# Rows fetched by a transposing transfer in the expert loop, and a front and tail with eleven front units

### What is the reference?

```python
h = _layernorm(x) * (1 + ca) + sa
x = x + ga * _L0_attn_ref(h, A_real, A_imag, B, C)     # diagonal complex recurrence over 256 steps
h = _layernorm(x) * (1 + cb) + sb
x = x + gb * _L0_ffn_ref(h, ...)
...
shared = mean over 2 experts of gelu(xf @ sW1 + sb1) @ sW2 + sb2
gates = xf @ rW + rb
topk_vals, topk_idx = jax.lax.top_k(gates, 2)
w = softmax(topk_vals), put at the chosen experts
moe = sum over experts of w * (gelu(xf @ W1 + b1) @ W2 + b2)
return shared + moe
```

### What was edited?

In the loop SyncE issues two transfers per tile: one that transposes the row halves from DRAM straight into the layout that the first layer reads, and a small one for number and weight. The transposes on TensorE and both copies on VectorE are gone, with their semaphores. Outside the loop: eleven units instead of nine lie in the front steps, from step 9 on in two banks; five units instead of eight lie behind the loop, as a job of their own. Of the six result pieces VectorE adds one and TensorE five (before, four and two). The result table is laid out so that a partition's pieces are contiguous. Several memsets move from VectorE to GpSimd, and one copy of the output bias to ScalarE.

```diff
-JOBS = [(g, UNITS_G * g, UNITS_G * (g + 1)) for g in range(NG)]
+BEHIND = 5
+JOBS = ([(g, UNITS_G * g, UNITS_G * (g + 1)) for g in range(NG - 1)]
+        + [(NG - 1, UNITS_G * (NG - 1), UNITS - BEHIND), (NG - 1, UNITS - BEHIND, UNITS)])
...
-UNITS_TO = [0, 0, 0, 0, 0, 0, 1, 2, 3, 5, 7, 9]
+UNITS_TO = [0, 0, 0, 0, 0, 1, 2, 3, 5, 7, 9, 11]
...
-DVE_SUMS = 4
+DVE_SUMS = 1
...
         def hidden_of(u):
-            return psU0 if u < FRONT_UNITS or u % 2 == 0 else psU1
+            return psU0 if u < ONE_BANK or u % 2 == 0 else psU1
...
                 if from_tile(t, k, UNROLL):
-                    sp.wait_ge(r_num, t + (k + 1 - UNROLL))
-                sp.dma_start(xg[:, n, :], rows_dram[bass.ds(first_rows[k], P), :]).then_inc(s_xg[n], 16)
+                    sp.wait_ge(r_up, t + (k + 1 - UNROLL))
+                    sp.wait_ge(s_tag[n], uses(t, k))
+                sp.dma_start_transpose(xgT[:, n, :, :], rows_dram.bitcast(F16)[bass.ds(first_rows[k], P), 0:2 * D]).then_inc(s_xgT[n], 16)
+                sp.dma_start(tags[:, bass.ds(t + k, 1), :], rows_dram[bass.ds(first_rows[k], P), NUMBER:WEIGHT + 1]).then_inc(s_tag[n], 16)
...
-            bv = back_dram.rearrange("(i p k) d -> p i k d", p=P, k=TOPK)
+            bv = back_dram.rearrange("(p i k) d -> p i k d", p=P, k=TOPK)
...
+            def bias_high():
+                act.wait_ge(s_small, 48)
+                s.activation(b2h[:], b2_raw[:], ACT.Copy, scale=low_sb[:, 0:1]).then_inc(b2h_done, 1)
...
             def bias_halves():
-                v.memset(b2s[:], 0.0)
-                step(ts(b2_raw[:], b2_raw[:], WSCALE, None, ALU.mult))
-                step(v.tensor_copy(b2h[:], b2_raw[:]))
-                stt(b2s[0:2, :], b2h[:], low_sb[:, 0:1], b2_raw[:], ALU.mult, ALU.add).then_inc(b2_done, 1)
+                dve.wait_ge(b2h_done, 1)
+                stt(b2s[0:2, :], b2_raw[:], WSCALE, b2h[:], ALU.mult, ALU.subtract).then_inc(b2_done, 1)
...
-            def copy_turned(t, k):
-                n = k % UNROLL
-                dve.wait_ge(r_turned, t + (k + 1))
-                if from_tile(t, k, UNROLL):
-                    dve.wait_ge(r_up, t + (k + 1 - UNROLL))
-                v.tensor_copy(xgT[:, n, :, :], routedT[n % 2][:, 0:2 * P].rearrange("p (k t) -> p k t", k=2)).then_inc(r_xgT, 1)
-
-                v.tensor_copy(tags[:, bass.ds(t + k, 1), :], xg[:, n, NUMBER:WEIGHT + 1]).then_inc(r_num, 1)
...
             for n, (start, end) in enumerate(PIECES):
                 i = slice(start, end)
+                if n == 1:
+                    shared_base(len(JOBS) - 1)
                 if start == GT * (NG - 1):
-                    shared_base(len(JOBS) - 1)
                     dve.wait_ge(base_done, len(JOBS))
...
-            def turn_rows(t, k):
-                n = k % UNROLL
-                pe.wait_ge(s_xg[n], uses(t, k) + 16)
-                if from_tile(t, k, 2):
-                    pe.wait_ge(r_xgT, t + (k - 1))
-                for half in range(2):
-                    last = tr(routedT[n % 2][:, P * half:P * half + P], xg[:].bitcast(F16)[:, n, D * half:D * half + D], ident16[:])
-                last.then_inc(r_turned, 1)
-
             def first_layer(t, k):
                 n = k % UNROLL
-                pe.wait_ge(r_xgT, t + (k + 1))
+                pe.wait_ge(s_xgT[n], uses(t, k) + 16)
                 pe.wait_ge(r_first, t + (k + 1))
```

More of the change, by code:

```diff
@@ L59 @@
 SKIP = 1000000
+BIAS_AT = 20
+SECOND_BANK_FROM = 9
 SENT_AT = {7: (0, 1), 8: (1, 4), 9: (4, 6), 10: (6, 7)}
@@ L151, in program @@
         sh = sb("sh", [P, GT, D])
-        xg, xgT = sb("xg", [P, UNROLL, ROW], I32), sb("xgT", [P, UNROLL, 2, P], F16)
+        xgT = sb("xgT", [P, UNROLL, 2, P], F16)
         tags, to_row = sb("tags", [P, ENTRIES, 2], I32), sb("to_row", [P, UNROLL], I32)
@@ L170, in program @@
         routedU = [psU0, psU1, psT1, psV]
-        routedT = [b[:].bitcast(F16) for b in (psT2, psA)]
         routedY = [psY, psG]
@@ L180, in program @@
         dve_done, pool_done = sem("dve_done"), sem("pool_done")
-        const_done, cast_done = sem("const_done"), sem("cast_done")
+        set_first, const_done, cast_done = sem("set_first"), sem("const_done"), sem("cast_done")
         tanhc_done, silu_done, mods_done, mod_copied, mod8_done, ca_done = (
@@ L193, in program @@
         lo_late = sem("lo_late")
-        whi_done, wlo_done, b2_done = sem("whi_done"), sem("wlo_done"), sem("b2_done")
+        whi_done, wlo_done, b2h_done, b2_done = sem("whi_done"), sem("wlo_done"), sem("b2h_done"), sem("b2_done")
         swhi_done, swlo_done, rw_done = sem("swhi_done"), sem("swlo_done"), sem("rw_done")
@@ L202, in program @@
         s_sent, s_zero = sem("s_sent"), sem("s_zero")
-        s_xg = [sem(f"s_xg{n}") for n in range(UNROLL)]
+        s_tag = [sem(f"s_tag{n}") for n in range(UNROLL)]
+        s_xgT = [sem(f"s_xgT{n}") for n in range(UNROLL)]
         s_yg = [sem(f"s_yg{n}") for n in range(UNROLL)]
-        r_turned, r_num, r_xgT, r_up, r_act, r_down, r_y, r_row, r_seen, r_first, r_bias, r_second = (
-            sem(n) for n in ("r_turned", "r_num", "r_xgT", "r_up", "r_act", "r_down", "r_y", "r_row", "r_seen",
+        r_up, r_act, r_down, r_y, r_row, r_seen, r_first, r_bias, r_second = (
+            sem(n) for n in ("r_up", "r_act", "r_down", "r_y", "r_row", "r_seen",
                              "r_first", "r_bias", "r_second"))
@@ L223, in program @@
         FRONT_UNITS = UNITS_TO[-1]
+        ONE_BANK = UNITS_TO[SECOND_BANK_FROM - 1]
         def hidden_of(u):
-            return psU0 if u < FRONT_UNITS or u % 2 == 0 else psU1
+            return psU0 if u < ONE_BANK or u % 2 == 0 else psU1
         def before_in_bank(u):
-            return u - 1 if u <= FRONT_UNITS else u - 2 if u > FRONT_UNITS + 1 else None
+            return next((w for w in range(u - 1, -1, -1) if hidden_of(w) is hidden_of(u)), None)
         def low_of(b):
@@ L350, in _ @@
             step(g.memset(half_pow[:, 1:], -0.5))
+            g.memset(turn[:, 0, 0:1], 1.0)
+            g.memset(turn[:, 1, 0:1], 0.0)
+            g.memset(mv2[:, :, 2], EPS).then_inc(set_first, 1)
             pool.wait_ge(m2_done, 1)
@@ L357, in _ @@
             g.memset(ones8[:], 1.0)
+            g.memset(rb_h[:], 0.0)
+            g.memset(rb_l[:], 0.0)
+            g.memset(b2s[:], 0.0)
+            g.memset(expert_i[:, 0:ENTRIES + 2:ENTRIES + 1], 0)
             g.memset(empty[:, 0:D], 0)
@@ L437, in take_numbers @@
                     pool.wait_ge(s_yg[n], uses(t, k))
-                pool.wait_ge(r_num, t + (k + 1))
+                pool.wait_ge(s_tag[n], uses(t, k) + 16)
                 g.tensor_copy(to_row[:, n:n + 1], tags[:, bass.ds(t + k, 1), 0]).then_inc(r_row, 1)
@@ L579, in _ @@
                     ratio(PARTS - 1)
+                if u == BIAS_AT:
+                    bias_high()
                 if (j := job_behind(u, OUT_LAG)) is not None:
@@ L606, in result @@
                     act.wait_ge(s_yg[n], uses(t, k))
-                act.wait_ge(r_num, t + (k + 1))
+                act.wait_ge(s_tag[n], uses(t, k) + 16)
                 s.activation(yg[:, n, :], routedY[n % 2][:, 0:D], ACT.Copy,
@@ L692, in _ @@
             condition()
-            v.memset(mv2[:, :, 2], EPS)
             for i in range(QT):
@@ L697, in _ @@
             dve.wait_ge(mod_pow, 1)
-            v.memset(turn[:, 0, 0:1], 1.0)
-            v.memset(turn[:, 1, 0:1], 0.0)
+            dve.wait_ge(set_first, 1)
             tt(turn[:, 0, 1:2], ar, rmod, ALU.mult)
@@ L851, in tiles @@
                 step(ts(tile_f[:, 1, :], tile_f[:, 1, :], float(NE * RG), None, ALU.min))
-                v.memset(expert_i[:, 0:ENTRIES + 2:ENTRIES + 1], 0)
                 v.tensor_copy(expert_i[:, 1:ENTRIES + 1], tile_f[:, 0, :])
@@ L890, in small_halves @@
                 ts(p_("rW"), p_("rW"), WSCALE, None, ALU.mult)
-                v.memset(rb_h[:], 0.0)
-                v.memset(rb_l[:], 0.0)
+                dve.wait_ge(const_done, 1)
                 step(ts(rb_sb[:], rb_sb[:], WSCALE, None, ALU.mult))
@@ L976, in routed @@
                     take_first(t, k + 1, experts[k + 2])
-                    copy_turned(t, k + 1)
                 if isinstance(t, int) and t + k == 0:
@@ L988, in _ @@
                 shared_base(j)
-            copy_turned(0, 0)
             tile_steps(dve, routed, experts_from)
@@ L1088, in up @@
                     pe.wait_ge(swlo_done, NS)
-                if u == FRONT_UNITS + 1:
+                if hidden_of(u) is psU1 and before_in_bank(u) is None:
                     pe.wait_ge(scan_done, BATCH)
@@ L1219, in routed @@
             def routed(t, k, _):
-                if inside(t, k + 1):
-                    turn_rows(t, k + 1)
                 if inside(t, k):
@@ L1226, in routed @@
                     second_layer(t, k - 2)
-            turn_rows(0, 0)
             shared_back(len(JOBS) - 2)
@@ L1257 @@
```

(4 more changed lines are left out.)

### What does the profiler show before the change?

One profiled execution on the slowest core, in us unless ns is written; L12 is line 12 of the kernel. 1 busy time (PEld: TensorE's weight loads), 2 busy tenths in 40 slices (PEclk: granted clock), 3 DMA queues, 4 the chain that ended last, 5 costly groups with the idle time before them and its releaser, 6 DMA issues.

```text
span 194.8 us, 5159 instructions
## 1 busy us (share of the span) xinstructions
PE 155.6 (80%) x1373; PEld 120.3 (62%) x1373; DVE 134.3 (69%) x587; ACT 118.9 (61%) x317; POOL 114.3 (59%) x158
## 2 busy tenths in 40 slices
PE   0540766754959899999829999999999999989970
PEld 0420645644635435444329999999999999964440
DVE  2999999999773537857409758768677767610675
ACT  3156266763745659864406778878878888855410
POOL 0525378773488777778700587778778777771000
PEclk9999999997888999999987999999999999999998
DMA  5946893010012231133121222222222222001972
GB/s 183 334 183 173 290 394 113 8 53 27 29 57 83 68 100 56 55 104 103 41 68 44 70 73 74 68 76 68 77 63 63 70 68 57 27 22 12 321 227 89
DMA packets 22408, 19.91 MB, mean 102 GB/s; under 512 B 3038, under 2 KB 18666, under 8 KB 22394
## 3 DMA queue, kind: packets, MB, share of 16 engines
q1 hardware_dynamic: 19680, 14.75, 25.0%
q0 software_dynamic: 2272, 4.24, 6.8%
q10 hardware_dynamic: 442, 0.76, 1.2%
HBM read 12.80 MB, written 6.34 MB: 98 GB/s over the span
## 4 chain that ended last, share of the span: by engine, by line
PE 37%; DVE 23%; POOL 16%; issue 12%; DMA 9%; ACT 1%; SPq 1%; POOLq 0%; DVEq 0%
POOL expert_rows L401 15%; PE psY L1216 10%; PE psG L1216 9%; DMA w_raw<-expert_results 3%; DVE gs L784 2%; PE psU L1202 2%; PE psU L1203 2%; PE psU L1201 2%; DVE xh L793 2%; DVE gs L776 2%; DMA expert_results<-results,to_row 2%; DVE stats L663 2%; DMA fst<-in_first 2%; DVE psU L764 1%; PE psT L1187 1%
## 5 line engine op out<-in xcount | busy, mean ns | idle before, releaser
L446 POOL DMA_INDIRECT expert_results<-results,to_row x39 | 39.1, 1003 | 20.2 <-issue 9.1
L401 POOL DMA_INDIRECT expert_rows<-rows,pos x32 | 32.8, 1027 | 12.0 <-issue 11.7
L527 ACT ACTIVATE hs<-psU,par 128x512 f32<-128x512 f32 x32 | 22.0, 688 | 15.9 <-PE psU L1097 15.9
L598 ACT ACTIVATE hs<-psU,b_now 128x128 f32<-128x128 f32 x80 | 22.8, 368 | 11.4 <-PE psU L1203 9.1
L961 DVE COPY gs<-w1hl 128x1024 f16 x39 | 17.3, 444 | 10.8 <-issue 10.8
L1216 PE MATMUL psY<-gd,hs 128*128 128x128 f32 x160 | 22.2, 282 | 0.0
L1216 PE MATMUL psG<-gd,hs 128*128 128x128 f32 x152 | 21.1, 282 | 0.0
L1216 PEld LDWEIGHTS psY<-gd,hs 128*128 128x128 f32 x160 | 19.4, 192 | 0.0
L1216 PEld LDWEIGHTS psG<-gd,hs 128*128 128x128 f32 x152 | 18.5, 192 | 0.0
L1039 PE MATMUL psV<-h1T,par 128*128 128x256 f32 x16 | 6.9, 523 | 13.7 <-DVE psU L764 12.9
L439 POOL COPY to_row<-tags 128x1 int32 (+1 forms) x39 | 13.5, 347 | 6.0 <-DVE tags L955 5.9
(11 more groups left out here) (227 smaller groups left out, 454.0 us busy)
## 6 DMA issues: line engine op xcount, KB each, us to landing
w_raw<-in_w SPq DMA_DIRECT2D x20, 256.0 KB, 6.0
xg<-expert_rows SPq DMA_DIRECT2D x39, 65.0 KB, 1.8
x_sb<-in_x SPq DMA_DIRECT2D x4, 256.0 KB, 5.0
mtab<-modulation SPq DMA_DIRECT2D x8, 128.0 KB, 3.3
rows<-rows SPq DMA_DIRECT2D x8, 128.0 KB, 2.2
w_raw<-expert_results SPq DMA_DIRECT2D x4, 256.0 KB, 6.8
w_raw<-expert_results SPq DMA_DIRECT2D x2, 512.0 KB, 5.2
expert_results<-results,to_row POOLq DMA_INDIRECT x39, 2.2
```

The lines of the kernel that those rows point to most:

```text
L401: g.indirect_dma_start(rows_dram, bass.IndirectOffsetOnAxis(ap=pos[:, n:n + 1], axis=0), rows[:, n // TOPK, n % TOPK, :], None).then_inc(s ...
L446: g.indirect_dma_start(back_dram, bass.IndirectOffsetOnAxis(ap=to_row[:, n:n + 1], axis=0), yg[:, n, :], None, bounds_check=T * TOPK - 1, ...
L527: s.activation(hs[:, u % 4, :], hidden_of(u)[:], ACT.Gelu, bias=p_("b1")[:, r:r + 1], scale=1.0 / WSCALE).then_inc(act_done, 1)
L598: last = s.activation(hs[:, n, ch * P:ch * P + P], routedU[n][:, ch * P:ch * P + P], ACT.Gelu, bias=b1_now[:, n, ch:ch + 1], scale=1.0 / W ...
```

### How fast was the old version?

| what | value |
|---|---|
| time, median of 3 runs (lowest to highest) | 197.22 us (196.33 to 200.19) |
| the profiled execution: time, span | 196.61 us, 194.8 us |
| PE, DVE, ACT, POOL busy | 155.6, 134.3, 118.9, 114.3 us |
| 95 to 100 us: PE busy | 1.64 us of 5 |
| 100 to 110 us: PE busy | 8.87 us of 10 |
| 130 to 150 us: PE, DVE, ACT, POOL busy | 20.00, 14.83, 16.75, 15.57 us of 20 |
| 178 to 195 us: PE, DVE busy | 10.73, 9.57 us of 17 |
| granted TensorE clock, mean (1.00 is full) | 0.969 |
| plain fetch of a tile's rows, issue to landing | 1.8 us |

### What did the forecast say?

The prediction took TensorE to bound the loop over 39 expert tiles, at 1.79 us per tile. Loop, tail and front gains summed as 197.2 - 4.3 - 2 - 0.5 = 190.5 us, range 187 to 213.

### Did it help?

| what | before | after |
|---|---|---|
| median time | 198.37 us (196.33 to 200.19, 4 runs) | 214.05 us (213.27 to 214.69, 4 runs) |
| span of the profiled execution | 194.8 us | 211.4 us |
| first fetch of rows issued | 99.1 us | 99.9 us |
| last second-layer matmul begins | 173.0 us | 191.2 us |
| from there to the end | 21.8 us | 20.2 us |

A forecast was written before the change was run, and what follows sets the result against it.

The forecast's parts named there:

- The new cost is on the DMA engines: Loop: the transposing transfer's price falls on the DMA engines, where SyncE's queue takes about 0.27 us per tile, the scatters 0.18 us.
- stays hidden up to about five times that price: Loop: transposing transfer plus tags stays hidden up to about five times 0.27 us per tile; two to four times expected.
- The expected gain of the loop: Loop: taking TensorE's two transposes away gains 39 x 0.11 = 4.3 us.
- if every tile arrives turned in time: Loop: the condition set on the 4.3 us gain, with four buffers expected to hide the transposing transfer.
- The tail: Behind the loop: three units fewer clear the matmuls running past the landing; 1.5 to 2 us gained.
- The forecast of 0.85 us of TensorE per 256 columns: Behind the loop: moved additions cost TensorE about 0.85 us per 256 columns after the landing.
- The front: Before the loop: moved unit fits TensorE's idle 3.4 us between 95 and 100 us; dropped memsets give perhaps 0.5 us.
- The strongest way to the other side: Loop: transposing transfer holds DMA engines eight times as long, about 2.45 us per tile, 220 us; slower by over 2% 0.34.

### Why was the prediction wrong?

**The main cause.** SyncE's sequencer became the bound of the loop. Its transposing-transfer instruction holds it for 1.17 us where the plain fetch held it for 0.33 us, the second transfer per tile (number and weight) adds 0.34 us and its surroundings, and with loop and wait instructions SyncE needs 2.22 us per tile, while TensorE had given a tile 1.79 us. Over 39 tiles the loop went from 73.9 to 91.3 us. With a plain transfer of the same bytes in its place (the rows then arrive unturned) the kernel took 192.94 us; with the transposing transfer kept and the small transfer left out (number and weight are then not the reference's), 193.48 us. The changed kernel took 214.05 us, the one before 198.37 us.

**The step that failed** is "The new cost is on the DMA engines", and with it "stays hidden up to about five times that price". The prediction priced the transposing transfer by what it takes of the 16 DMA engines, and the time SyncE needs to issue two transfers per tile stands in no term of its sum. On the engines the forecast was even too gloomy: two to four times the plain price was expected, and it was 1.4 times (0.39 us per tile against 0.27 us). What ran out was the instruction stream of the engine that issues, which has no row among the busy times. The trace of the kernel before could have shown the danger in part: the view of the fetch's line has its instruction at 0.33 us, so the new second transfer alone had a known price, and the rest of SyncE's turn could have been added up against TensorE's. The 1.17 us themselves stood in no row of it.

The Trainium skill, DMA: Bandwidth & Descriptors, under "Why a DMA increments its semaphore by 16 and not by 1", lists sequencer time by instruction for what it calls previous generations: 512 cycles for a copy, 631 for a transpose of small tiles from HBM. An estimate from these figures is that a transpose holds the sequencer 1.23 times as long as a copy. The trace has 1173 ns against 333 ns, 3.5 times, and the measurement decides. The page counts decoding and executing in the sequencer and leaves out the data transfer; with half the data the instruction still took 1.10 us, which agrees.

**The expected gain of the loop** (4.3 us, two transposes at 0.11 us per tile for 39 tiles) was about right in size and never came due, for it held only "if every tile arrives turned in time". With the plain transfer, which leaves TensorE's turn out and makes issuing cheap, the loop took 69.2 us, and in the kernel with the old loop and the new front and tail 73.9 us: 4.7 us. TensorE went from 1.79 to 1.67 us per tile there (the second layers of a tile and of the next but one begin 3.34 us apart in its chain), and GpSimd at 15.70 us busy of 20 did not become the bound.

**The tail** (1.5 to 2 us gained) was about right: its stretch fell from 21.8 to 20.2 us in the changed kernel, 1.6 us, but with the same tail behind the old loop only to 20.6 us, 1.2 us, and the sum took the upper end of 2 us. The limit was named rightly: TensorE's additions after the landing keep VectorE waiting, 0.87 and 0.30 us for the first two. The forecast of 0.85 us of TensorE per 256 columns fits as well: the last additions of 256 columns begin 0.87 us apart.

**The front** (0.5 us gained) can't be told. The first fetch came 0.8 us later in the changed kernel's profile (99.9 us), but with the same front and only the transfer made plain it was issued at 96.9 us. The fetch waits for GpSimd's last scatter of rows, which began at 97.1 us in the one and at 94.0 us in the other, and at 96.2 us in the kernel before; TensorE's idle time, into which the prediction put a unit, does not bound it. What moves the scatters by 3 us was not found. All that is measured is the front and tail together, 1.3% (interval 0.1% to 2.6%).

**The strongest way to the other side** that the prediction named was that the transposing transfer holds the DMA engines eight times as long as the plain one, 2.45 us per tile and about 220 us. It had the right place, the transfer. That its time lies near the measured 214.05 us is luck: the engines were held 1.4 times as long, and the period of 2.23 us came from SyncE.

**Two sums** of the prediction are slightly off, and nothing hangs on it: its terms add up to 190.4 us and not 190.5 us, and eight times 0.27 us with the scatters' 0.18 us makes 2.34 us and not 2.45 us.

The Trainium skill, VectorE: DVE Perf Modes, "Rules for kernel authors", says to turn 128x128 on TensorE where a destination in PSUM is acceptable, and by the crossbar of the DMA otherwise. The changed kernel agrees: TensorE's turn cost 0.11 us per tile with VectorE's copies hidden, against 0.84 us more of SyncE, which was the bound. Where SyncE had room the crossbar did no harm: with the small transfer left out TensorE was busy for 20.00 of 20 us again, without its turn.

### What carries over to other kernels?

An engine that only issues transfers has a budget like any other: add up its instructions per turn of the loop, with the register steps between them, and hold the sum against the turn's bound before moving work to it. SyncE has no line in the busy times, so read its instructions from the view of the transfer's line or from the chain; a chain that runs along SPq without a wait is a full SyncE, however idle the DMA engines are. If a transposing transfer is to pay here, SyncE has to issue fewer or wider transfers per tile. The small transfer alone was the difference between 214 and 193 us; giving it to another engine, or fetching several tiles by one transfer, was not tried.

### What did the runs show of the hardware?

- A transposing transfer of 128 x 256 float16 numbers from DRAM held SyncE for 1.17 us, one of 128 x 128 for 1.10 us, a plain one of the same 64 KB for 0.34 us. Between these two sizes the price is nearly all per instruction.
- It landed 2.4 us after issue (median), the plain one after 1.9 us, and half the width after 2.2 us.
- Together with the tags it took 0.39 us of the 16 DMA engines per tile, 1.4 times the plain fetch's 0.27 us. Little of that is the transposing: a plain transfer of the row halves with the same tags took 0.36 us (17.9% of 60 us for 30 tiles), and the transposing one without the tags 0.33 us (16.8% for 31 tiles).
- TensorE's granted clock was 0.50 between 105 and 110 us of the changed kernel, its lower level (1.2 of 2.4 GHz), after TensorE had been busy for 1.47 us from 100 to 104 us and idle from 104 to 105 us, waiting for rows; in the kernel with the plain transfer it was 1.00 from 95 to 105 us. The kernel before had such a stretch too: 0.50 from 101 to 104 us, after 0.08 us of work from 97 to 101 us. What it cost the changed kernel, whose loop SyncE bound, is not shown.
- The start of the loop moved by several microseconds between profiled executions with nearly the same front (first fetch at 96.8 to 101.7 us), more than the front's edits were meant to bring, and always came 1.9 to 2.0 us after the end of GpSimd's last scatter of rows.
